# Split keys written to DRAM in both shifted copies, and read back in rows twice as long

**Trace summary.** One profiled execution on the slowest core, in us unless ns is written; L12 is line 12 of the kernel. 1 busy time (PEld: TensorE's weight loads), 2 busy tenths in 40 slices (PEclk: granted clock), 3 DMA queues, 4 the chain that ended last, 5 costly groups with the idle time before them and its releaser, 6 DMA issues.

```text
span 444.8 us, 11629 instructions
## 1 busy us (share of the span) xinstructions
PE 356.5 (80%) x4419; PEld 241.3 (54%) x4419; DVE 336.5 (76%) x969; ACT 249.0 (56%) x600; POOL 175.2 (39%) x255
## 2 busy tenths in 40 slices
PE   0284786987797989989988898999999895899573
PEld 0222634764683568547654666466747574676320
DVE  6754678487968896889788978896699665966553
ACT  0332431773386549755875487657865792385223
POOL 4435032204122436244733464357245731033316
PEclk9996677899999989999999999999999996999859
DMA  5700495082019000910074005500540063000000
GB/s 168 167 29 0 125 155 123 6 175 33 3 53 158 2 3 5 181 50 3 4 152 78 4 4 134 75 3 3 136 72 4 4 149 59 4 4 26 0 25 24
DMA packets 26724, 26.75 MB, mean 60 GB/s; under 512 B 3885, under 2 KB 22381, under 8 KB 26669
## 3 DMA queue, kind: packets, MB, share of 16 engines
q1 hardware_dynamic: 26668, 26.01, 27.9%
HBM read 17.09 MB, written 8.91 MB: 58 GB/s over the span
## 4 chain that ended last, share of the span: by engine, by line
PE 37%; DVE 26%; DMA 21%; ACT 7%; issue 5%; POOL 1%; SPq 1%; DVEq 0%; POOLq 0%; ACTq 0%
DMA ks<-k_parts 14%; DVE xn L1063 7%; PE bank_S L678 7%; DMA k_parts<-k 5%; ACT scaled L863 5%; DVE rmax L1212 4%; PE bank_T L570 4%; PE bank_Y L623 4%; PE bank_Y L614 3%; PE bank_O L697 3%; PE bank_Y L616 3%; PE bank_Y L615 3%; PE bank_T L560 2%; DVE st L1033 2%; PE bank_T L602 2%
## 5 line engine op out<-in xcount | busy, mean ns | idle before, releaser
L863 ACT ACTIVATE scaled<-bank_Y,gms 128x128 f32<-128x128 f32 x336 | 94.0, 378 | 76.7 <-PE bank_Y L616 75.9
L678 PE MATMUL bank_S<-qx,ks 114*128 114x128 f16 (+1 forms) x1024 | 76.3, 225 | 19.4 <-DMA ks<-k_parts 12.2
L1212 DVE TRANSPOSE_TENSOR_REDUCE rmax<-bank_S 128x32 f32<-128x1024 f32 x64 | 77.4, 1228 | 7.8 <-PE bank_S L678 7.8
L678 PEld LDWEIGHTS bank_S<-qx,ks 114*128 114x128 f16 (+1 forms) x1024 | 64.6, 101 | 33.0 <-DMA ks<-k_parts 16.6
L878 ACT ACTIVATE pr<-bank_S 128x1024 f32<-128x1024 f32 x64 | 65.0, 1030 | 18.6 <-PE bank_S L678 17.9
L476 POOL TENSOR_TENSOR twos<-scaled 128x256 f32<-128x256 f32 x32 | 24.3, 760 | 98.1 <-ACT scaled L863 98.1
L462 POOL TENSOR_TENSOR rstd<-ve,mhalf 128x4 f32<-128x4 f32 x24 | 24.5, 1020 | 91.1 <-DVE ve L1041 91.1
L614 PE MATMUL bank_Y<-we_hi,xt_lo 128*128 128x512 f16 x128 | 51.9, 406 | 7.1 <-DVE odd L1141 3.1
L615 PE MATMUL bank_Y<-we_hi,xt_hi 128*128 128x512 f16 x128 | 51.6, 403 | 0.0
L616 PE MATMUL bank_Y<-we_lo,xt_hi 128*128 128x512 f16 x128 | 51.3, 401 | 0.0
L1063 DVE TENSOR_SCALAR xn<-x,mv,rstd 128x128 f32<-128x128 f32 x96 | 46.2, 572 | 5.5 <-POOL rstd L462 5.5
(11 more groups left out here) (117 smaller groups left out, 687.9 us busy)
## 6 DMA issues: line engine op xcount, KB each, us to landing
ks<-k_parts SPq DMA_DIRECT2D x16, 384.0 KB, 7.8
k_parts<-k SPq DMA_DIRECT2D x8, 432.0 KB, 2.9
q_parts<-q SPq DMA_DIRECT2D x8, 384.0 KB, 2.4
qx<-q_parts SPq DMA_DIRECT2D x16, 192.0 KB
ks<-in_k_rows SPq DMA_DIRECT2D x2, 1056.0 KB
qx<-in_q_rows SPq DMA_DIRECT2D x2, 1056.0 KB
x<-in_x SPq DMA_DIRECT2D x8, 256.0 KB, 5.3
out<-y SPq DMA_DIRECT2D x8, 256.0 KB, 4.3
```

The costliest lines, as they stand in the source:

```text
L678: last = nc.tensor.matmul(bank[s][:, c * P:(c + 1) * P], ks[pb][0:rows, c, n % 2, (n // 2) * P:(n // 2 + 1) * P], qx[pb][0:rows, c, :, n * ...
L863: last = nc.scalar.activation(scaled[f][:, t % 2, slot, :], bank[n][:, (e - first) * P:(e - first + 1) * P], ACT.Copy, scale=gms[:, t, f, ...
L1212: nc.vector.tensor_reduce(rmax[:, n // 4, :, n % 4, :], bank[s][:, :].rearrange("p (h v q) -> p h v q", v=2, q=32), AX.X, ALU.max, apply_t ...
```

**Timings so far.**

| quantity | before |
|---|---|
| time, median of 3 runs (lowest to highest) | 446.53 us (446.38 to 449.09) |
| the profiled execution's own time | 447.0 us |
| its span in the profile | 444.8 us |
| TensorE / VectorE / ScalarE / GpSimd busy | 356.5 / 336.5 / 249.0 / 175.2 us |
| DMA moved, and share of 16 engines' time | 26.75 MB, 27.9% in the main queue |
| chain that ended last: `ks` read, `k_parts` store | 14%, 5% of the span |
| median issue to landing: `k_parts` store, `ks` read | 2.9, 7.8 us |

**Computes.**

```python
H, W, pad = 16, 64, 32           # heads, block of queries, half window; Dh = 8
q, k, v = split(x @ w_qkv)       # x: 8 sequences x 512 tokens x 128
kn = neighborhood(k)             # per block of 64 queries the keys around it
logits = einsum('bnqhd,bnkhd->bhnqk', q_blocks, kn) * scale
win = (rel >= -pad) & (rel <= pad - 1)
logits = where(win & inside_the_sequence, logits, -1e9)
attn_local = softmax(logits)
```

**Patch.**

`k_parts` holds both shifted copies side by side, 2 x 512 for each row, so the store becomes two transfers, each of 1,024 B rows and together 768 KB where one transfer of 432 KB stood. The read of `ks` becomes one transfer with rows of 2,048 B where two transfers had rows of 1,024 B; it moves the same 768 KB. In rounds that have a stage "b" and a store or a load, the SyncE queue now waits until `ks` has landed before it issues that store or load.

```diff
+STACKED = 16
...
-        k_dram = nc.dram_tensor("k_parts", (P, TERMS, KEYS), F16).ap()
+        k_dram = nc.dram_tensor("k_parts", (P, TERMS, 2, SEQ), F16).ap()
...
-        signal("k_in_dram", 16)
-        signal("k_stacked", 2 * 16)
+        signal("k_in_dram", 2 * 16)
+        signal("k_stacked", STACKED)
...
-                sp.dma_start(k_dram, k3[:, :, :]).then_inc(sems["k_in_dram"], 16)
+                for v in range(2):
+                    sp.dma_start(k_dram[:, :, v, :], k3[:, :, v * W:v * W + SEQ]).then_inc(sems["k_in_dram"], 16)
...
-                sp.wait_ge(sems["k_in_dram"], r.nth("k_in_dram", 16, "b"))
+                sp.wait_ge(sems["k_in_dram"], r.nth("k_in_dram", 2 * 16, "b"))
                 sp.nop(nofuse=True)
-                for v in range(2):
-                    sp.dma_start(ks[pb][0:STACK, :, v, :], k_dram.rearrange("(c jd) t w -> (jd t) c w", c=PAIRS)[:, :, v * W:v * W + SEQ])\
-                        .then_inc(sems["k_stacked"], 16)
+                sp.dma_start(ks[pb][0:STACK, :, :, :].rearrange("r c v w -> r c (v w)"), k_dram.rearrange("(c jd) t v w -> (jd t) c (v w)", c=PAIRS))\
+                    .then_inc(sems["k_stacked"], 16)
...
+                if "b" in r.stages and ("f" in r.stages or "x" in r.stages):
+                    sp.wait_ge(sems["k_stacked"], r.nth("k_stacked", STACKED, "b"))
+                    sp.nop(nofuse=True)
                 if "f" in r.stages:
                     store(r)
                 if r.i >= 0 and "x" in r.stages:
                     load(r)
...
-                    pe.wait_ge(sems["k_stacked"], r.nth("k_stacked", 2 * 16, "b"))
+                    pe.wait_ge(sems["k_stacked"], r.nth("k_stacked", STACKED, "b"))
```

**Effect.** The kernel now needs 1.5% more time.

The kernel became slower: 454.03 us (median of 4 runs) against 446.45 us for the kernel before on the same chip, a ratio of 1.0146 with a 95% interval of 1.0106 to 1.0187. The forecast was 441.5 us, with a range from 437 to 447 us. The profiled execution took 452.9 us, with a span of 451.0 us (444.8 before). TensorE, VectorE and ScalarE were busy for 354.3, 337.5 and 248.6 us, hardly other than before.

A forecast was written before the change was run, and what follows sets the result against it. TensorE's 12.2 us of waiting for keys bounds the gain. Keys 0.8 to 1.9 us earlier per round give 5 to 10 us over six or seven waits; about two thirds counted, about 5 us less: 441.5 us, range 437 to 447.

The forecast's parts named there:

- The bound by TensorE's wait: TensorE idles for the key read 12.2 us in seven waits, 2.7% of the span, about the most to gain.
- The store: Key store to DRAM grows by 344 KB: about 1.3 us more at 262 to 292 GB/s, plus 0.3 us issue.
- The rival that the prediction named: Key store's 768 rows of 1,024 B at 129 GB/s: 3 to 4 us more, some 453 us; slower-by-over-1% chance 0.12.
- The read: Key read from DRAM, 786 KB, falls from 6.1 us to 4.0 to 5.1 us with rows of 2,048 B.
- The wait ahead of store and load: Holding back the store of results (262 KB, about 1 us alone) takes that traffic out of the key read.
- what it took to be hidden behind the read of the queries: Part of the longer key store's cost is hidden while the queries' read, 393 KB, runs; no size given.

**Why the prediction was wrong.**

**Main cause of the outcome.** The larger store puts more on the way of the keys through DRAM than the read gives back. Forecast were 441.5 us, with the keys 0.8 to 1.9 us earlier in each round; measured were 454.03 us, with the keys later. In the sixth of the eight rounds, the one compared here, the way from the first store issue to the landing of the read went from 12.21 to 13.01 us: the store from 2.90 to 4.31 us, the read from 9.26 to 8.64 us. Over all eight rounds the way grew by 4.7 us, unevenly, and the span by 6.2 us; where the other 1.5 us, ahead of the third round, come from is not shown. With the second copy left unstored, and all else as in the change, the time fell from 454.0 to 448.4 us, and the way in that round to 12.27 us. The new wait is not what costs: without it the change took 455.06 us, against 447.09 us for the kernel before in that group of runs.

**The bound by TensorE's wait: right in kind.** The prediction held that the 12.2 us for which TensorE waits for the keys are about the most to be gained. That wait is where the time moved: it rose to 17.0 us, and when the keys were read to other partitions in the kernel before it fell to 5.1 us and the time by 8.7 us. But a small wait bounds only what can be gained: when the way of the keys grew, the rounds grew with it. Over the fourth to eighth rounds both grew by 3.7 us.

**The store: right in its sum.** It was put at 1.3 us more for its bytes and 0.3 us for the second issue; the time from first issue to landing rose by 1.41 us. The 262 to 292 GB/s behind that sum were read where the engines were only partly busy (a DMA share of 0.75 and 0.87). With all engines busy it was 397 GB/s before and, with the shorter rows, 336 to 341 GB/s after, so part of the agreement is luck. The rival that the prediction named, rows of 1,024 B stored at the 129 GB/s of the reads, gave about the right time, some 453 us, and keys about 1 us later in each round. They did come later, by 0.8 us in the round compared, but not for that cause, as these rates show.

**The read: this step failed.** The prediction let it fall by 1.0 to 2.1 us, from 6.1 us to between 4.0 and 5.1 us; it fell by 0.6 us. The 6.1 us themselves, 786 KB at 129 GB/s, lay well under the 9.26 us that the read took in the same trace. For the gain the prediction took 153 to 198 GB/s from the loads of constants at the start, which have rows of 2,048 B, and put their speed down to the length of the rows. Those loads differ from the key read in other things as well: they fill partitions 48 to 113, and the keys partitions 0 to 47, and they copy each row of a small constant eight times along its partition. The read moved at 131 to 172 GB/s. Two runs separate the length of the rows from the partitions. With both copies stored but read by two transfers in rows of 1,024 B, the read took 8.74 us instead of 8.64, and the ratio to the kernel before was 1.0129, where the change had 1.0146. With rows of 2,048 B on partitions 40 to 87 of a spare tile it took 6.1 us, and the kernel 441.85 us. The kernel before, read to those partitions in rows of 1,024 B, agrees: 6.3 us, and 438.28 us. So where the read lands sets its time, and its row length does not. That it is the partitions, and not something else about the spare tile, was not tried by itself, since no run read to partitions 0 to 47 of that tile.

The Trainium skill, "SBUF — State Buffer", section "Door 1: The DMA port swizzle", gives a rule that would account for this: the partitions of a transfer decide how many of 16 ports the DMA engines can write through, and 0 to 63 reach only eight. By its table the 48 partitions from 0 sit unevenly on those eight ports, eight on each of four and four on each of the others, while 40 to 87 sit on twelve ports with four each. The runs agree in direction, 131 to 172 against 204 to 238 GB/s; the ports themselves appear in no trace here.

**The 0.6 us that the read did give** is not the rows' either, as two reads in rows of 1,024 B took nearly the same. The read of the queries runs ahead of the key read on the same engines, and a later key read finds more of it done. This agrees with the run that stored only the first copy, where the key read began 1.4 us earlier in its round and took 9.30 us; no run took the queries' read away, so that part is argued.

**The wait ahead of store and load: right that it harms nothing, too large in its gain.** The prediction put the store of results at about 1 us that leaves the key read. Without that 1 us, its terms for the read (1.0 to 2.1 us less) and the store (1.6 us more) come to between 0.6 us more and 0.5 us less, not to the 0.8 to 1.9 us earlier on which it counted; what it took to be hidden behind the read of the queries it did not price. The wait alone, in the kernel before, brought about 0.4% (444.87 against 447.09 us); in the two rounds with a store and no load that can be compared the read went from 9.26 to 9.19 and from 9.30 to 9.28 us. The store reads the on-chip memory while the key read writes it, and that it therefore costs the read nothing is a guess from these two pairs of numbers; two rounds that also had a load of inputs beside the read gained 1.1 and 0.4 us.

**What stays open.** With only the first copy stored the kernel took 448.4 us, and the kernel before with the wait alone 444.9 us, though the way of the keys differs by only 0.13 us in the round compared (12.27 against 12.14). That round is not typical: over the eight rounds of the two profiled executions the way differs by 3.5 us in sum, 0.9 of it in the first round, which stored both copies there. Why it is longer in the others, by up to 0.7 us, stays open, and so does the rest of the 6.2 us by which the spans of these two executions differ.

**What to carry to other kernels.**

Before a rate is taken from one transfer for another, compare the partitions that both touch, not only the length of their rows: here the same 768 KB took 8.7 us on partitions 0 to 47 and 6.1 us on 40 to 87. A high DMA share does not say that the engines are doing their best; it stood above 1 at 131 GB/s and at 238 GB/s. When bytes are added to the store of a trip through DRAM so that the read may run better, the store's price is certain, and the read's gain should be tried by itself first.

**What the runs showed of the hardware.**

- A read of 768 KB in rows of 1,024 or 2,048 B ran at the same speed on the same partitions (8.74 and 8.64 us on partitions 0 to 47), and on partitions 40 to 87 in about 6 us with either (6.3 us from the first issue, and 6.1 us).
- While queries and keys were stored from 128 partitions, the keys in rows of 1,024 B, the engines moved 336 to 341 GB/s, about twice or more the 131 to 172 GB/s of the read to 48 partitions. With the keys' rows at 3,456 B it was 397 GB/s.
- Before a read landed, next to nothing moved for a while: 14 GB/s and less in the last 1.5 us in the changed kernel, on partitions 0 to 47, and nothing in the last 0.7 us of the read to 40 to 87.
